# Second feed-forward product of two row tiles as seven block products

**Trace summary.** One profiled execution on the slowest core, in us unless ns is written; L12 is line 12 of the kernel. 1 busy time (PEld: TensorE's weight loads), 2 busy tenths in 40 slices (PEclk: granted clock), 3 DMA queues, 4 the chain that ended last, 5 costly groups with the idle time before them and its releaser, 6 DMA issues.

```text
span 1172.5 us, 18418 instructions; the slowest of 8 cores (1164.5 to 1172.5 us)
## 1 busy us (share of the span) xinstructions
PE 1135.4 (97%) x5514; PEld 524.1 (45%) x5514; DVE 660.2 (56%) x1329; ACT 508.4 (43%) x793; POOL 240.8 (21%) x316
## 2 busy tenths in 40 slices
PE   4899999999999999999999998999999999999998
PEld 2344444444444444444444443444444444444443
DVE  4576664444444465656666645666655666666553
ACT  2224364343433245555555432444444444444432
POOL 3300221111111122232223352211112221111000
PEclk9999999999999999999999999999999999999999
DMA  9965798599999869999999997734444444453434
GB/s 280 331 197 145 188 271 188 157 252 226 214 239 226 217 171 235 244 235 225 241 258 240 232 248 208 189 99 99 101 104 104 100 104 104 105 107 86 86 90 114
DMA packets 208930, 212.83 MB, mean 182 GB/s; under 512 B 162752, under 2 KB 162752, under 8 KB 208832
## 3 DMA queue, kind: packets, MB, share of 16 engines
q1 hardware_dynamic: 179200, 109.40, 40.0%
q0 software_dynamic: 29632, 102.25, 32.0%
HBM read 146.84 MB, written 29.36 MB: 150 GB/s over the span
## 4 chain that ended last, share of the span: by engine, by line
PE 76%; DMA 4%; issue 1%; DVE 0%; ACT 0%; ACTq 0%; DVEq 0%; SPq 0%; POOLq 0%
PE pb L781 36%; PE pb L760 35%; PE pb L807 5%; DMA pt<-pr 3%; DMA stg<-w_c 1%; PE pb L801 1%; ACT pr L1072 0%; DVE fb L883 0%; DVE stg L955 0%; DVE xr L965 0%; DVE mx L915 0%; DVE obT L1024 0%; PE pb L819 0%; ACTq L1071 0%; ACTq L1067 0%
## 5 line engine op out<-in xcount | busy, mean ns | idle before, releaser
L781 PE MATMUL pb<-big,pt 128*128 128x512 bf16 (+1 forms) x2048 | 468.6, 380 | 7.6 <-DMA pt<-pr 7.6
L760 PE MATMUL pb<-big,tin 128*128 128x512 bf16 (+1 forms) x2048 | 467.2, 379 | 1.2 <-PEq L210 1.2
L781 PEld LDWEIGHTS pb<-big,pt 128*128 128x128 bf16 x2048 | 200.3, 98 | 251.0 <-issue 11.5
L760 PEld LDWEIGHTS pb<-big,tin 128*128 128x128 bf16 x2048 | 199.7, 98 | 239.0 <-issue 1.6
L906 DVE SCALAR_TENSOR_TENSOR fb<-pb,st,big 128x512 f32<-128x512 f32 x128 | 95.6, 747 | 135.3 <-PE pb L760 91.4
L883 DVE TENSOR_SCALAR_CACHE_REDUCE fb<-pb 128x512 f32<-128x512 f32 x128 | 87.9, 688 | 143.8 <-PE pb L760 126.2
L1093 ACT ACTIVATE fb<-fb 128x512 f32<-128x512 f32 x128 | 80.1, 626 | 190.1 <-DVE fb L906 189.9
L671 POOL DMA_DIRECT2D stg<-w_c x116 | 62.1, 537 | 346.9 <-DVE stg L955 147.9
L1131 ACT ACTIVATE stg<-stg,st 128x1024 f32<-128x1024 f32 x64 | 77.5, 1238 | 122.5 <-DMA stg<-w_c 121.9
L339 PE MATMUL pb<-xnT,wk 128*128 128x512 bf16 x512 | 115.8, 384 | 4.7 <-ACT xnT L479 4.7
L1072 ACT ACTIVATE pr<-fb,st 128x512 bf16<-128x512 f32 x128 | 90.5, 710 | 53.8 <-DVE st L891 53.8
(11 more groups left out here) (91 smaller groups left out, 697.6 us busy)
## 6 DMA issues: line engine op xcount, KB each, us to landing
stg<-w_c POOLq DMA_DIRECT2D x116, 512.0 KB, 6.9
wv<-x_keys SPq DMA_DIRECT2D x16, 512.0 KB, 8.0
tab<-rope_c SPq DMA_DIRECT2D x32, 256.0 KB, 9.3
x<-x_keys SPq DMA_DIRECT2D x16, 512.0 KB, 14.1
xr<-x_keys SPq DMA_DIRECT2D x16, 512.0 KB, 7.5
partial<-xr SPq DMA_DIRECT2D x16, 512.0 KB, 5.3
stg<-x_keys POOLq DMA_DIRECT2D x16, 512.0 KB, 5.3
xr<-partial SPq DMA_DIRECT2D x16, 512.0 KB, 4.3
```

The lines of the kernel that those rows point to most:

```text
L760: mm = e.matmul(FB[k % 4][:], tin[t % 2][:, j * 128:(j + 1) * 128], (big0[:, c * 4096 + j * 512:c * 4096 + (j + 1) * 512] if t < 16 else w ...
L781: return e.matmul(bank[h][:], pt[:, c * 512 + s * 128:c * 512 + (s + 1) * 128], (big1[:, c * 4096 + s * 1024 + h * 512:c * 4096 + s * 1024 ...
```

**Starting point.**

| what | value |
| --- | --- |
| median of 3 runs | 1171.65 us (1169.93 to 1176.05) |
| profiled execution: time, span of its slowest core | 1174.06 us, 1172.5 us |
| TensorE matmuls (PE) | 1135.4 us, 97% of the span |
| VectorE (DVE) | 660.2 us, 56% |
| ScalarE (ACT) | 508.4 us, 43% |
| GpSimd (POOL) | 240.8 us, 21% |
| L760, `front`: 2048 matmuls | 467.2 us |
| L781, `second`: 2048 matmuls | 468.6 us |
| L906, DVE eviction of one `front` block, mean | 747 ns |
| L915, DVE row maximum of one chunk, mean | 675 ns |
| L617, transpose of one chunk, issue to landing, median | 2.3 us |

**Reference program.**

```python
q = n @ Wq.T + bq;  k = n @ Wk.T + bk;  v = n @ Wv.T + bv
q = q * t + rotate_every_two(q) * t;  k = k * t + rotate_every_two(k) * t   # t: sin/cos table
attn = softmax(q @ k.T / sqrt(512)) @ v
def qlinear(x, w, b):
    sx = 127 / max(abs(x), axis=-1);  xq = clip(round(x * sx), -128, 127)   # whole numbers
    sw = 1 / mean(abs(w));            wq = clip(round(w * sw), -1, 1)       # -1, 0, 1
    return (xq @ wq.T) / (sx * sw) + b
h = gelu(qlinear(layernorm(n), w1, b1))      # 1024 -> 4096
out = x + attn + qlinear(h, w2, b2)          # 4096 -> 1024
```

**Patch.** The second product of the feed-forward half is done for two row tiles at once. With the 4096 inputs split in two halves, the 1024 outputs in two halves and the two row tiles as two block rows, the 2x2 block product is formed with seven block products of 16 matmuls instead of eight. It needs four sums of blocks of the row tiles (S1, S2 on VectorE, S3, S4 on GpSimd) and four sums of blocks of the weights (on VectorE, once, so that the stored second weight has seven blocks in place of four). The products are put together with eleven VectorE operations and two ScalarE copies for each pair of tiles, where there were four VectorE operations. The transposed row tiles become float16 and lie in two buffers, `ae` for even and `ao` for odd tiles.

```diff
 SP  def transpose(t, c):
+        if t >= 18:
+            p = (t - 16) // 2
+            e.wait_ge(p_pr, 7 * (p - 1) + (5 if t % 2 else 2))
+            e.wait_ge(p_s, 4 * p)
+            e.wait_ge(p_sg, 4 * p)
...
+            e.dma_start_transpose(out=(ao if t % 2 else ae)[:, c, :].rearrange(...),
+                                  in_=prh[:, c * 512:(c + 1) * 512]).then_inc(p_tr[c], 16)
 SP  for i in range(32):                      # unchanged in order
         for c in range(8): transpose(i, c)
...
         if 17 <= i + 2 < 32:                 # tin of tile i + 2, two transposes
...
 GpSimd
+    def row_sum(p, m):
+        for h in range(2):
+            a11, a12 = ae[:, 2 * h:2 * h + 2, :], ae[:, 4 + 2 * h:6 + 2 * h, :]
+            a21 = ao[:, 2 * h:2 * h + 2, :]
+            s2, s3, s4 = [sm[:, j, 2 * h:2 * h + 2, :] for j in (1, 2, 3)]
+            if m == 3:
+                e.wait_ge(p_s, 4 * p + 1 + h)
+                e.tensor_tensor(out=s3, in0=a11, in1=a21, op=ALU.subtract).then_inc(p_sg, 1)
+            else:
+                e.wait_ge(p_s, 4 * p + 3 + h)
+                e.tensor_tensor(out=s4, in0=a12, in1=s2, op=ALU.subtract).then_inc(p_sg, 1)
-    for f in range(3, 16):
-        shape_row(f)
-        if f + 2 < 16:
-            next_row(f + 2)
+    for f in range(3, 20):
+        if f >= 5 and f % 2:
+            row_sum((f - 5) // 2, 3)
+        if f < 16:
+            shape_row(f)
+            if f + 2 < 16:
+                next_row(f + 2)
+        if f >= 5 and f % 2:
+            row_sum((f - 5) // 2, 4)
 TensorE
+    def block(p, m, lhs, col, hf):
+        for k in range(8 * hf, 8 * hf + 8):
+            c, s = k // 4, k % 4
+            mm = e.matmul(block_bank(p, m)[:], lhs[:, c, s * 128:(s + 1) * 128],
+                          w2s[k // 2][:, (k % 2) * 3584 + col * 512:(k % 2) * 3584 + (col + 1) * 512],
+                          start=(k == 0), stop=(k == 15))
...
+    for p in range(8):                       # p1 to p7: the block products, in halves of 8 matmuls
+        t = 18 + 2 * p
+        # (p < 7 for front, p > 0 for p7(p - 1))
+        front(t, 0); p7(p - 1, 0); front(t, 1); p7(p - 1, 1); front(t, 2); front(t, 3)
+        for n, (f, hf) in enumerate(((p1, 0), (p1, 1), (p2, 0), (p2, 1))):
+            f(p, hf); front(t, 4 + n)
+        for c in range(4): front(t + 1, c)
+        for n, (f, hf) in enumerate(((p5, 0), (p5, 1), (p6, 0), (p6, 1))):
+            f(p, hf); front(t + 1, 4 + n)
+        p4(p, 0); p4(p, 1); p3(p, 0); p3(p, 1)
+    p7(7, 0); p7(7, 1)
 VectorE
+    quantize(k), for each pair of pieces of the second weight: four more tensor_tensor, 128x512 in fp8
+    row_sum(p, 0): S1 = a21 + a22, row_sum(p, 1): S2 = S1 - a11, each in two halves of 128x1024 float16
+    out_part(p, 1 to 11): 128x512 float32, the products scaled and added to the rows
 VectorE loop, step i
+    if i >= 18 and i % 2 == 0:
+        if c < 2: row_sum((i - 18) // 2, c)
+        if 4 <= c <= 5: out_part((i - 18) // 2, c - 3)
+        if c == 7: out_part(..., 3); out_part(..., 4)
+    if i >= 19 and i % 2 and c <= 4:
+        for n in ((5, 6), (7,), (8,), (9,), (10, 11))[c]: out_part((i - 19) // 2, n)
```

More of the change, by code:

```diff
@@ L53 @@
 SX2 = 276
-SC2 = 278
+SC2 = 284
 AMX = 280
@@ L536, in build_nc, with block_bank, slot, stage_buf @@
             b1s = [big0[:, c * 4096 + 2048:c * 4096 + 3072].bitcast(F32) for c in range(8)]
-            w2s = [big1[:, c * 4096:c * 4096 + 2048].bitcast(F8) for c in range(8)]
+            w2s = [big1[:, c * 4096:c * 4096 + 3584].bitcast(F8) for c in range(8)]
+            ae = pt.bitcast(F16)[:].rearrange("p (c f) -> p c f", c=8)
+            ao = big0.bitcast(F16)[:].rearrange("p (c f) -> p c f", c=8)[:, :, 3072:3584]
+            sm = wv.bitcast(F16)[:].rearrange("p (m c f) -> p m c f", m=4, c=4)
+            m1 = ob.bitcast(F32)[:]
+            p5c = obT.bitcast(F32)[:]
+            u2, u3 = bb[:, 0:512], bb[:, 512:1024]
+            def block_bank(p, m):
+                return pb[4 + (7 * p + m) % 4]
+            def slot(q, k):
+                return wpr[q % 2][:, k * 512:(k + 1) * 512]
+            def stage_buf(k):
+                return wst[k % 4] if k < 32 else wst[(k - 32) % 3]
+            def stage_sem(k):
+                return p_ws[k % 4] if k < 32 else p_ws[(k - 32) % 3]
+            def stage_count(k):
+                return 16 * ((64 - NA + k) // 4 + 1) if k < 32 else 16 * ((96 - NA) // 4 + (k - 32) // 3 + 1)
             FB, OB = pb[0:4], [pb[4:6], pb[6:8]]
@@ L555, in build_nc @@
             p_wq = sem("p_w_quantized")
-            p_sp = [sem(f"p_w_spilled{i}") for i in range(4)]
+            p_sp = [sem(f"p_w1_spilled{i}") for i in range(4)]
+            p_tq = sem("p_w2_sum_made")
+            p_s2 = [sem(f"p_w2_spilled{i}") for i in range(2)]
+            p_pr = sem("p_block_product_done")
+            p_cp = sem("p_block_copied")
+            p_s = sem("p_row_sum_made")
+            p_sg = sem("p_row_sum_made_pool")
             p_w1 = [sem(f"p_w1_loaded{i}") for i in range(8)]
@@ L651, in _ @@
                                     in_=xqb[t % 2][:, h * 512:(h + 1) * 512]).then_inc(p_in[t % 2], 16)
[L652 to L655, removed]
+                        if i >= 19 and i % 2:
+                            p = (i - 17) // 2
+                            e.wait_ge(p_od, 11 * (p - 1) + 8)
+                            store_out(2 * p - 2, 0, 2)
+                            e.wait_ge(p_od, 11 * (p - 1) + 11)
+                            store_out(2 * p - 1, 0, 2)
+                            load_partial(2 * p)
+                            load_partial(2 * p + 1)
                         if 1 <= i <= 16:
@@ L659, in _ @@
                             e.dma_start(out=part_d[t * 128:(t + 1) * 128, :], in_=xr[t % 2][:]).then_inc(p_st[t % 2], 16)
[L660 to L664, removed]
+                    e.wait_ge(p_od, 11 * 7 + 2)
+                    store_out(14, 0, 1)
+                    e.wait_ge(p_od, 11 * 7 + 8)
+                    store_out(14, 1, 2)
+                    e.wait_ge(p_od, 11 * 7 + 10)
+                    store_out(15, 1, 2)
+                    e.wait_ge(p_od, 11 * 7 + 11)
+                    store_out(15, 0, 1)
+                    e.wait_ge(p_st[0], 16 * 17)
                     e.wait_ge(p_st[1], 16 * 17)
@@ L668, in _, with stage_sum, stage_round @@
                 def _(e):
[L669 to L674, removed]
+                    def stage_sum(k):
+                        u = k - NA
+                        e.dma_start(out=wst[u % 4], in_=wsrc(k)).then_inc(p_ws[u % 4], 16)
+                    def stage_round(k):
+                        e.dma_start(out=stage_buf(k), in_=qsrc(k)).then_inc(stage_sem(k), 16)
+                    for k in range(NA, NA + 4):
+                        stage_sum(k)
                     e.memset(stc(MAGW), MAGIC32)
@@ L682, in _ @@
                             e.wait_ge(p_abA, (k - NA) // 2 + 1)
-                        stage(k - NA + 4)
+                        if k + 4 < 64:
+                            stage_sum(k + 4)
+                        else:
+                            stage_round(k + 4 - 64)
                     def load_row(f):
@@ L688, in _ @@
                         e.wait_ge(p_q2, k + 1)
-                        if k < 60:
-                            stage(64 - NA + k + 4)
-                        if k == 60:
+                        if k < 31:
+                            stage_round(k + 4)
+                        elif 32 <= k < 61:
+                            stage_round(k + 3)
+                        if k == 61:
+                            load_row(0)
+                        if k == 62:
                             e.dma_start(out=gamma, in_=d["gamma_bc"]).then_inc(p_gb, 16)
-                        if k == 61:
+                        if k == 63:
                             e.dma_start(out=beta, in_=d["beta_bc"]).then_inc(p_gb, 16)
[L695 to L698, removed]
+                        if k < 32:
+                            e.wait_ge(p_wq, k + 1)
+                            e.dma_start(out=w1dst(k), in_=wof[k % 4]).then_inc(p_sp[k % 4], 16)
+                        elif k % 2:
+                            q = (k - 32) // 2
+                            e.wait_ge(p_tq, 4 * q + 4)
+                            e.dma_start(out=w2dst(q), in_=wpr[q % 2][:, 0:3584]).then_inc(p_s2[q % 2], 16)
+                    e.wait_ge(p_s2[1], 16 * 8)
+                    load_row(1)
                     def load_w1(c):
@@ L731, in _ @@
                     next_row(3)
-                    for b in range(4):
-                        e.wait_ge(p_sp[b], 16 * 16)
+                    e.wait_ge(p_s2[0], 16 * 8)
                     load_w2(0)
@@ L768, in second @@
                         e.wait_ge(p_tr[c], 16 * (t + 1))
-                        if c == 0 and 2 <= t <= 17:
+                        if c == 0 and t >= 2:
                             e.wait_ge(p_wev, 2 * (t - 1))
```

(200 more changed lines are left out.)

104 lines of the change are left out of this document (57 added, 47 removed).

**Outcome.** Run time went up by 10.8%.

The changed kernel takes 1300.48 us (median of 4 runs; 1172.49 us before, taken beside it): 1.108 times the time, 95% interval 1.104 to 1.112. It is slower, by 128 us, where 1220 us was forecast. One of the four runs took 1423 us, with half of the cores at a lower granted clock; the ratio is that of the other three (1298.5 to 1300.9 us).

What follows compares the result with a forecast made beforehand. TensorE was taken to bound the feed-forward stage, busy for all 320 us at full clock. 1171.65 us less 27.6 us of matmuls plus 79 us of waits gave 1223, taken as 1220 us; range 1183 to 1243 us.

Steps and rivals of the forecast that it cites:

- The main cause: Feed-forward pairs: late S4 delays eight transposes and `tin` behind them; TensorE waits 14 us in five pairs, 9 in a sixth: 79 us.
- both of its ends: From the even tile's last front block: `tin` lands at 42 us, TensorE wants it after 128 matmuls, at 27.6 us.
- should fit into its idle 40%: VectorE's other added work, weight sums and output parts, fits into its idle 40%; no time was added for it.
- a sum at 1.1 us: Estimated time of a VectorE sum, in the chain ending at about 18 us after the even tile's last front block.
- the clock: Feed-forward stage: TensorE taken at full clock, 0.2155 us per matmul; no term for a lower clock.
- the stage ahead: Before the feed-forward half: no loss was in the sum; the weight sums were to fit into VectorE's idle time.
- the saving itself: Feed-forward block products: eight pairs of tiles lose 16 matmuls each, 128 in all, 27.6 us less.
- quick GpSimd sums: GpSimd's float16 sums at half of 2.35 us, with VectorE reaching chunk 4 some 8 us earlier: about 1155 us.

**Why the prediction was right in direction and wrong in size.**

**The main cause was named.** The forecast said that the last row sum (S4), on GpSimd behind a load, holds up the transposes of the even tile, and with them the next pair's input, which stands behind them on the same queue; TensorE would wait 14 us in each of five pairs and 9 us in a sixth, 79 us. Measured on core 3: 14.1, 10.9, 11.5, 12.2 and 12.5 us in five pairs, 0.9 us in the sixth, 62 us; all waits for that input in the feed-forward half were 68.6 us. With only the input's transposes moved ahead of the others the kernel took 1226.6 us, not 1300.5: this order cost 74 us, more than half of the 128 us lost, and is the main cause of the outcome. With the two GpSimd sums (S3, S4) moved to VectorE instead it took 1236.7 us, and with both edits 1199.2 us.

That each wait came out near its forecast is in part luck, since both of its ends were wrong. In one pair (tiles 20 and 21), counted from the end of the even tile's last `front` block, the input came after 46.7 us and not 42, and TensorE came to it after 35.8 us and not 27.6, because it had been stopped and slowed on the way.

On core 3 the change lost 151 us against the 27.6 us saved, where the forecast had 79: 66 us of waits for the input from tile 18 on, 28 us of waits for evictions, some 30 us of matmuls at a lower clock, 22 us ahead of tile 18, and 5 us in small terms. Only the first of these stood in its sum.

**The step that failed** was that VectorE's added work "should fit into its idle 40%", with a sum at 1.1 us, a price for which no row was given; the forecast counted the sums in its chain, but put what they do to VectorE's evictions at nothing. VectorE's busy share did leave room, but S2 took 2.82 us a half, not 1.1, because GpSimd was working beside it; with GpSimd's row scaling cut to 16 columns the same S2 took 0.70 us. In VectorE's order an eviction stands behind S2, and TensorE waited for evictions 28.2 us, five of the seven times for 5.2 to 5.5 us. It took both neighbours to make these stops so long: with S3 and S4 off GpSimd and S2 still slow they were at most 2.2 us, and with S2 fast and S3 still on GpSimd, where it holds up two centrings, at most 1.3 us. Four more sums put on VectorE made these waits shorter (11.3 us in all): the fault was the neighbour, not the load. The Trainium skill says of this, in "SBUF — State Buffer", Who interferes with whom, that a VectorE instruction with two SBUF inputs contends with a GpSimd instruction that reads SBUF, as the second input comes through a read interface that both share, and that a VectorE instruction in a 2-port mode contends too. The traces agree: 0.70 us alone against 2.82 us beside GpSimd for S2, and at most 2.45 us against a median of 0.29 us for a centring.

**A term was missing:** the clock. The forecast counted matmuls at full clock throughout. Behind a wait the granted clock was 0.50, and eight matmuls took 3.57 us in place of 1.89. From the first block of tile 18 to the end the kernel took 519.8 us on core 3, and 404.0 us before, though it does 64 matmuls (13.8 us) fewer there: 129.6 us lost. Of these 97 us are waits (66 us for the input, 28 us for evictions, 3 us for sums). Some 30 us are matmuls at the lower clock: TensorE was busy for 418.1 us with 1792 matmuls, which take 386.2 us at full clock. They stand behind eleven waits of 4.1 to 14.1 us and one of 2.4 us. The Trainium skill's "TensorE: Matmul & The Clock Gate", What's actually happening, gives the two levels as 1.2 and 2.4 GHz, set by how busy the array has been; the rows of short stretches show just these two ratios, 0.50 behind a wait and 1.00 ahead of it.

**A second term was sized at nothing:** the stage ahead. The first feed-forward block began 9.5 us later on core 3 (708.2, not 698.7 us); the attention product had waited 7.6 us for its transposes before, and 17.9 us after. The passage from there to tile 18 lost about 12 us more (68.4 us with 64 matmuls fewer, 69.9 us before). The weight sums were suspected; leaving most of them out gave back 5.9 us, hardly more than the runs spread. What the trace shows is ScalarE waiting 15 us longer for the loads of the weights that it rounds ahead of the exponentials, all of it at the pieces of the second weight; why the loads are late stays open.

**Right was** the saving itself: 128 matmuls at 0.2155 us, 27.6 us. With the input first, all sums on VectorE, and GpSimd's row scaling and most weight sums cut, TensorE was busy for every microsecond of 820 to 1120 us at full clock, and a pair took 51.7 us in place of 55.3 us. Even then the whole took 1177.4 us, as before the change: what the feed-forward half gained went into the attention stage and the passage. The fastest kernel that still computes the reference, with the input first and all sums on VectorE, took 1199.2 us, 1.019 times before. The strongest way to a faster time in the forecast, quick GpSimd sums, did not come: they took 2.1 to 2.3 us each, as priced.

**What to carry to other kernels.**

Before work is taken off the bounding engine, follow every queue that runs in program order and ask what now stands in front of the next load: here two small transposes behind eight that wait for a late sum cost 74 us. Price an operation of two SBUF inputs by what GpSimd does at that moment, not by its time alone, and let a cut in matmuls count only where the engine does not stop: the stops of 4 to 14 us here were each followed by matmuls at half clock, some 30 us in all.

**What the runs showed of the hardware that was not expected.**

- A float16 sum of two SBUF inputs, 128x1024, on VectorE: 0.68 to 0.70 us with GpSimd idle, 2.82 us beside a GpSimd operation on SBUF, with little spread (2.821 to 2.828 us in 820 to 1140 us); the instruction is held for about as long as GpSimd's runs (2.4 to 2.6 us).
- The same kind of sum took GpSimd 2.1 to 2.3 us, about three times VectorE's time alone, so that moving two sums to GpSimd gave VectorE more waiting than it took work off it: in a pair, two centrings beside S3 took 3.7 us in place of 0.6, and one output part beside S4 3.2 us in place of 0.74, where the four half sums would have been 2.7 us.
- The granted clock stood at 0.50 right after a wait of 5.17 us, as it did after one of 10.87 us. With all row sums on VectorE there were shorter waits: behind five of 1.98 to 2.17 us, eight matmuls took 1.89 to 2.77 us; with GpSimd's row scaling cut alone, they kept 1.89 us behind all nine waits of 0.6 to 1.3 us for an eviction.
